# A transformer layer on one core: a product of zeros in idle ramp units, and the second FFN product with tokens on partitions

### What is the reference?

```python
xn = _modulate(_layernorm(x, ln1_w, ln1_b), shift_a, scale_a)
q, k, v = ...                                  # 256 -> 256 each, 16 heads of 16
attn = softmax(einsum('bhqd,bhkd->bhqk', q, k) / sqrt(hd))
x = x + (attn_out @ wo + bo)
xn = _modulate(_layernorm(x, ln2_w, ln2_b), shift_f, scale_f)
h = gelu(xn @ w1 + b1)
x = x + (h @ w2 + b2)
```

### What does the change do?

Two things are changed. In the ramp, each unit that has no side work gets one product of zeros (128x128 by 128x512 float32, into the bank that later collects the weighed values) behind its four maxima and its scores. In the FFN, `Y` is now one item for each 128 tokens: the hidden activations are the stationary operand and w2 moves, 256 columns wide, so that tokens come out on partitions. `Z`, its transposes, and ScalarE's copy to `mlp_out_t` are gone; VectorE adds the PSUM tile to x directly, 128x256 at a time. The bias b2 is broadcast to all partitions by a DMA and added to x by GpSimd.

```diff
         PIECES = {"T": 1, "Q": 2, "K": 2, "V": 2, "turn": 1, "out": 1, "A": 1, "O": 2, "N": 1, "H": 1,
-                  "Y": FC, "Z": 1}
-        ON_VECTOR = ("turn", "out", "O", "Z")
+                  "Y": FC}
+        ON_VECTOR = ("turn", "out", "O", "Y")
...
         def outputs(tg, *chunks):
-            return [("Y", tg, c, f) for f in chunks for c in range(DC)]
+            return [("Y", tg, t, f) for f in chunks for t in range(4)]
...
         for tg in range(1, TG):
-            tail_work += (hidden(tg, 0, 1) + pieces(("Z", tg - 1, 0), ("Z", tg - 1, 1)) +
-                          hidden(tg, *range(2, FC)) + outputs(tg, *range(FC)))
-        tail_work += pieces(("Z", TG - 1, 0), ("Z", TG - 1, 1))
+            tail_work += hidden(tg, *range(FC)) + outputs(tg, *range(FC))
...
-            for tg in range(TG):
-                for pr in range(2):
-                    sp.wait_ge(*finished(("Z", tg, pr)))
-                    t = 4 * tg + 2 * pr
-                    sp.dma_start(out_tiles[:, t:t + 2, :], x_sb[:, t:t + 2, :]).then_inc(out_stored, 16)
+            for t in range(0, NT, 2):
+                sp.wait_ge(*finished(("Y", t // 4, t % 4 + 1)))
+                sp.dma_start(out_tiles[:, t:t + 2, :], x_sb[:, t:t + 2, :]).then_inc(out_stored, 16)
...
+            def add_b2(b):
+                pool.wait_ge(xhat2_ready, TB * (b + 1))
+                for t in range(TB * b, TB * (b + 1)):
+                    nc.gpsimd.tensor_tensor(x_sb[:, t, :], x_sb[:, t, :], b2_all[:, :], ALU.add).then_inc(b2_added, 1)
...
             for tg in range(TG):
                 if tg == 2:
+                    add_b2(0)
                     root2(1)
                 for c in range(DC):
                     split(("N", tg, c))
+            add_b2(1)
...
-                elif kind == "Y":
-                    _, tg, c = item
-                    f, feats = piece, slice(c * P, (c + 1) * P)
+                else:
+                    _, tg, t = item
+                    f, tokens = piece, slice(t * P, (t + 1) * P)
                     pe.wait_ge(hid_ready, tg * FC + f + 1)
-                    last = three_products(to, (w2_high[:, f, feats], w2_low[:, f, feats]),
-                                          (hid_high[:, f, :], hid_low[:, f, :]), f == 0, f == FC - 1)
+                    last = three_products(to[:, 0:D], (hid_high[:, f, tokens], hid_low[:, f, tokens]),
+                                          (w2_high[:, f, :], w2_low[:, f, :]), f == 0, f == FC - 1)
                     if f == FC - 1:
-                        last.then_inc(act_psum, 1)
-                else:
-                    _, tg, pr = item
-                    pe.wait_ge(*finished(("Y", tg, DC - 1)))
-                    for t in range(2):
-                        for c in range(DC):
-                            at = (2 * pr + t) * P
-                            last = nc.tensor.transpose(to[:, t * D + c * P:t * D + (c + 1) * P],
-                                                       mlp_out_t[:, c, at:at + P], ident[:, :])
-                    last.then_inc(dve_psum, 1)
+                        last.then_inc(dve_psum, 1)
...
+                if s < 0 and not side_work[s]:
+
+                    zero_sums(1)
...
-                elif kind == "Y":
-                    if which and part == 0:
-                        act.wait_ge(dve_psum, place["Z", which - 1, 1])
-                    nc.scalar.activation(mlp_out_t[:, part, :], src, ACT.Identity,
-                                         bias=cols[:, B2 + part:B2 + part + 1]).then_inc(act_done, 1)
...
-                    t = 4 * which + 2 * part
-                    nc.vector.tensor_tensor(x_sb[:, t:t + 2, :], src.rearrange("p (t d) -> p t d", d=D),
-                                            x_sb[:, t:t + 2, :], ALU.add).then_inc(dve_done, 1)
+                    t = 4 * which + part
+                    dve.wait_ge(b2_added, t + 1)
+                    nc.vector.tensor_tensor(x_sb[:, t, :], src[:, 0:D], x_sb[:, t, :], ALU.add).then_inc(dve_done, 1)
...
             for tg in range(1, TG):
+                for t in range(4):
+                    read_bank(("Y", tg - 1, t))
                 for f in range(FC):
                     split_hidden(tg, f)
-                    if f == 3:
-                        for pr in range(2):
-                            read_bank(("Z", tg - 1, pr))
-            for pr in range(2):
-                read_bank(("Z", TG - 1, pr))
+            for t in range(4):
+                read_bank(("Y", TG - 1, t))
```

More of the change, by code:

```diff
@@ L16 @@
 TERMS = [(0, 0), (0, 1), (1, 0)]
-LN_W, LN_B, BT, COND, BQ, BK, B1, B2, BV = (0, 12), (2, 14), (4, 16), 8, 20, 22, 24, 32, 34
-NFIRST, NCOLS = 12, 36
+LN_W, LN_B, BT, COND, BQ, BK, B1, BV = (0, 12), (2, 14), (4, 16), 8, 20, 22, 24, 32
+NFIRST, NCOLS = 12, 34
 def layer_program(nc, x, cond, ln1_w, ln1_b, ln2_w, ln2_b, wq, bq, wk, bk, wv, bv, wo, bo,
@@ L84, in layer_program @@
         bo_all = sb("bo_all", [P, D], F32)
+        b2_all = sb("b2_all", [P, D], F32)
         ident = sb("ident", [P, P], F32)
@@ L114, in layer_program @@
         hid_full = sb("hid_full", [P, 4, 512], F32)
-        mlp_out_t = sb("mlp_out_t", [P, DC, 512], F32)
-        sb("rest_of_parts", [P, 1024], F32)
+        sb("rest_of_parts", [P, 2048], F32)
         wt_sb = attn0[:, :, :].rearrange("p t d -> p (t d)").rearrange("p (l c n) -> p l c n", l=2, c=DC)
@@ L150, in layer_program @@
         rsum_ready = sem("rsum_ready")
-        bo_added, w_high_made, w_split = sem("bo_added"), sem("w_high_made"), sem("w_split")
+        bo_added, b2_added, w_high_made, w_split = sem("bo_added"), sem("b2_added"), sem("w_high_made"), sem("w_split")
         stats2_step, var2_ready, std2_ready, rstd2_ready = (
@@ L391, in _ @@
             for at, vec in ((LN_W[1], ln2_w), (LN_B[1], ln2_b), (BT[1], bt_ffn), (BQ, bq), (BK, bk),
-                            (B1, b1), (B2, b2), (BV, bv)):
+                            (B1, b1), (BV, bv)):
                 load_rows(other_rows, at - NFIRST, vec, other_rows_in)
@@ L417, in _ @@
                     load_head(sp, p, h)
-            sp.dma_start(bo_all[:, :], bo.partition_broadcast(P)).then_inc(bo_in, 16)
+            for dst, src in ((bo_all, bo), (b2_all, b2)):
+                sp.dma_start(dst[:, :], src.partition_broadcast(P)).then_inc(bo_in, 16)
             sp.dma_start(wo_sb[:, :, :], wo.rearrange("(c k) n -> k c n", k=P)).then_inc(wo_in, 16)
@@ L430, in _ @@
                         load_head(sp, p + SLOTS, h)
-            for tg in range(TG):
-                for pr in range(2):
-                    sp.wait_ge(*finished(("Z", tg, pr)))
-                    t = 4 * tg + 2 * pr
-                    sp.dma_start(out_tiles[:, t:t + 2, :], x_sb[:, t:t + 2, :]).then_inc(out_stored, 16)
-            sp.wait_ge(out_stored, 16 * 2 * TG)
+            for t in range(0, NT, 2):
+                sp.wait_ge(*finished(("Y", t // 4, t % 4 + 1)))
+                sp.dma_start(out_tiles[:, t:t + 2, :], x_sb[:, t:t + 2, :]).then_inc(out_stored, 16)
+            sp.wait_ge(out_stored, 16 * NT // 2)
         @block.gpsimd
@@ L471, in add_bo @@
             def add_bo(b):
-                pool.wait_ge(bo_in, 16)
+                pool.wait_ge(bo_in, 32)
                 pool.wait_ge(xhat_ready, TB * (b + 1))
@@ L540, in _ @@
             modulation(0)
-            pe.wait_ge(other_rows_in, 16 * 8)
+            pe.wait_ge(other_rows_in, 16 * 7)
             nc.tensor.transpose(psum[:, 6, 0:NCOLS - NFIRST], other_rows,
@@ L836, in _ @@
                     read_bank(("N", tg, c))
-            for c in range(DC):
-                read_bank(("Y", 0, c))
             for tg in range(1, TG):
@@ L841, in _ @@
                     gelu(tg, f)
-                for c in range(DC):
-                    read_bank(("Y", tg, c))
         @block.vector
```

### What did one profiled run look like?

The page is one execution under the profiler, slowest core; times in us unless marked ns, Lnnn a source line. Parts: engine busy times, 40 slices in busy tenths (PEclk is TensorE's granted clock), DMA queues, the critical chain, the costliest instruction groups (busy, mean ns, idle before and its releaser), DMA issues.

```text
span 532.0 us, 7841 instructions
## 1 busy us (share of the span) xinstructions
PE 517.6 (97%) x2880; PEld 248.8 (47%) x2880; DVE 407.8 (77%) x763; ACT 339.2 (64%) x624; POOL 90.2 (17%) x89
## 2 busy tenths in 40 slices
PE   8999999999999999999999999999999999999996
PEld 4664533333333333333234443333333378788885
DVE  7569979999997799999878999998991057535170
ACT  2441658787877778877777768988788851514131
POOL 3063960000002330000220006610000001600000
PEclk9998959999999999999999999999999999999999
DMA  8288201340421044043004404040000000011011
GB/s 277 54 117 196 81 1 16 47 60 2 62 36 25 1 61 61 4 57 51 11 10 52 60 2 59 3 60 2 1 1 1 1 2 0 1 39 41 0 41 39
DMA packets 12414, 21.75 MB, mean 41 GB/s; under 512 B 2261, under 2 KB 8825, under 8 KB 11897
## 3 DMA queue, kind: packets, MB, share of 16 engines
q1 hardware_dynamic: 11424, 20.01, 22.5%
q10 hardware_dynamic: 952, 1.25, 0.8%
HBM read 6.44 MB, written 2.10 MB: 16 GB/s over the span
## 4 chain that ended last, share of the span: by engine, by line
PE 86%; ACT 4%; DVE 3%; SPq 3%; DMA 1%; issue 1%; POOL 0%; ACTq 0%; DVEq 0%; POOLq 0%
PE psum L688 23%; PE psum L659 19%; PE psum L651 16%; PE psum L671 12%; PE psum L567 4%; SPq L350 3%; PE psum L609 3%; DVE neg_half L928 2%; ACT probs L776 2%; PE psum L591 2%; PE psum L519 2%; PE psum L578 1%; DMA stack<-parts 1%; ACT out_t L821 1%; PE psum L617 1%
## 5 line engine op out<-in xcount | busy, mean ns | idle before, releaser
L928 DVE TENSOR_REDUCE neg_half<-psum 128x1 f32<-128x512 f32 x512 | 320.2, 683 | 31.0 <-PE psum L659 26.9
L776 ACT ACTIVATE probs<-psum 128x512 f32<-128x512 f32 x512 | 269.9, 603 | 76.2 <-PE psum L671 76.1
L671 PE MATMUL psum<-stack 49*128 49x512 f32 x512 | 187.8, 458 | 1.3
L659 PE MATMUL psum<-stack 48*128 48x512 f32 x512 | 174.3, 446 | 3.5 <-ACT probs L776 2.5
L659 PEld LDWEIGHTS psum<-stack 48*128 48x128 f32 x512 | 81.3, 189 | 144.6 <-ACT probs L776 72.3
L688 PE MATMUL psum<-probs,v_sb 128*17 128x512 f32 x1024 | 137.3, 608 | 0.3 <-ACT probs L776 0.2
L671 PEld LDWEIGHTS psum<-stack 49*128 49x128 f32 x512 | 80.4, 188 | 34.2 <-ACT probs L776 27.8
L998 DVE CAST stack<-hid_full 128x512 fp32r<-128x512 f32 x32 | 14.8, 461 | 36.6 <-ACT hid_full L784 36.5
L651 PE MATMUL psum<-xn_of,w_high 128*128 128x512 f32 x128 | 41.4, 404 | 1.2 <-DVE x_sb L963 1.2
L784 ACT ACTIVATE hid_full<-psum,cols 128x512 f32<-128x512 f32 x32 | 21.7, 690 | 29.6 <-PE psum L651 29.6
L651 PE MATMUL psum<-stack,w_high 128*128 128x512 f32 x128 | 39.5, 390 | 0.0
(11 more groups left out here) (81 smaller groups left out, 376.7 us busy)
## 6 DMA issues: line engine op xcount, KB each, us to landing
stack<-parts SPq DMA_DIRECT2D x90, 128.0 KB, 4.4
w_sb<-in_L_cond_w SPq DMA_DIRECT2D x2, 1024.0 KB, 7.8
out_dram<-x_sb SPq DMA_DIRECT2D x8, 256.0 KB, 2.3
x_sb<-in_x SPq DMA_DIRECT2D x3, 512.0 KB, 7.3
stack<-parts SPq DMA_DIRECT2D x9, 64.0 KB, 2.4
x_sb<-in_x ACTq DMA_DIRECT2D x1, 512.0 KB, 3.5
attn<-in_L_cond_wt_attn ACTq DMA_DIRECT2D x1, 512.0 KB, 6.7
attn<-in_L_cond_wt_ffn SPq DMA_DIRECT2D x1, 512.0 KB, 8.0
```

What stands on the lines that cost most here:

```text
L659: nc.tensor.matmul(psum[:, bank["M", unit, side, h], :], stack_side(p, h, KS, 0)[:, qc * P:(qc + 1) * P], stack_side(p, h, KS, 1)[:, side ...
L671: nc.tensor.matmul(psum[:, bank["E", step, j], :], stack_side(p, h, KS + 1, 1)[:, kc * P:(kc + 1) * P], queries[:, half, :, :], start=True ...
L776: nc.scalar.activation(probs[:, step % PROBS, j, :], psum[:, bank["E", step, j], :], ACT.Exp, scale=SCALE).then_inc(act_done, 1)
L928: nc.vector.tensor_reduce(neg_half[:, p % 2, side, TB * h + qc:TB * h + qc + 1], psum[:, bank["M", unit, side, h], :], axis=AX_X, op=ALU.m ...
```

### How long did it take before?

| | us |
|---|---|
| median of 3 runs (lowest, highest) | 533.8 (533.05, 536.08) |
| the profiled execution, by its own time | 533.8 |
| its span in the trace | 532.0 |
| TensorE busy | 517.6 (97%) |
| VectorE busy | 407.8 (77%) |
| ScalarE busy | 339.2 (64%) |
| GpSimd busy | 90.2 (17%) |

### What was predicted before the run?

The prediction took TensorE to set the pace where both edits act. Ramp -4.6, products +1.9, transposes -2.6 and end -2.6 gave -7.9 us: 525.2 us, range 520 to 530.

### Faster or slower?

The kernel now needs 0.81% less time.

| | before | after |
|---|---|---|
| median, us (lowest, highest) | 534.57 (533.05, 536.08; 5 runs) | 530.35 (529.74, 531.03; 5 runs) |
| ratio to before, 95% interval | | 0.9919 [0.9894, 0.9943] |
| span of the profiled execution, us | 532.0 | 528.6 |
| mean granted clock in it | 0.984 | 0.997 |

What follows compares the result with a forecast made beforehand.

Steps and rivals of the forecast that it cites:

- The failed step: Ramp: a product of zeros in units -9, -8, -3, -2 and -1 costs nothing and saves 4.6 us if the clock stays up.
- The clock part: Ramp: products of zeros fill TensorE's gap before the slice at clock 0.5, so that the clock stays up.
- three steps and part of a fourth: Ramp: with the clock up, three steps shrink by 1.44 us each and part of a fourth by about 0.3.
- The FFN: FFN, nearly all TensorE: 1.9 us more for products, 2.6 less for transposes, 2.6 less at the end.
- some 0.7 more for a bank: FFN: a wait for a bank that Z caused may go too, some 0.7 us, outside the sum.
- Twice as many weight loads: FFN, Y: loads hide almost wholly behind 256 columns; 384 x 0.12 = 46.1 us against 44.2, 1.9 us more.
- The rival: FFN, Y: loads do not overlap 256-column matmuls; 0.234 us a product, 46 us more, near 569 us; chance of slower 0.08.
- The transposes behind the product: FFN: the transposes go, 0.88 us a group, three times, 2.6 us less.
- At the end: End of kernel: ScalarE's 1.38 us, last transposes' 0.88 us and half of VectorE's last addition (0.3 us) go: 2.6 us less.

### Why was the prediction half wrong?

The measured gain, 534.57 to 530.35 us with ratio 0.9919 [0.9894, 0.9943], comes from the FFN edit. With only that edit the kernel took 530.74 us (ratio 0.9918 [0.9887, 0.9950]); with only the products of zeros in the ramp it took 534.74 us against 534.67 (ratio 1.0002 [0.9983, 1.0021]). The prediction had 8.6 us of gain, 4.6 of them from the ramp. In the traces the FFN edit is worth 3.45 us; the rest of the 4.2 us between the medians lies within the interval, and the profiled execution of the kernel before was 0.8 us under its median.

**The failed step: products of zeros in the ramp keep the clock up, at no cost, and so save 4.6 us.** The clock part came true at the place that it was about: TensorE's granted clock was at half (1.2 GHz) from 64.2 to 77.9 us before and at full speed there after. The 4.6 us did not come, and the trace shows three reasons. They are read from the starts of VectorE's reductions. A unit is one round of four such reductions, of score maxima, and takes 2.63 us in later steps at full clock. Units with negative numbers are the ramp, which has no weighing of values.

- *Size of the gain.* From the start of unit 0 to that of unit 3 it took 11.61 us at half clock and 8.32 us at full: 3.3 us less, where 4.6 was forecast. The forecast had three steps and part of a fourth shrink, by 1.44 us each. Two did: units 1 and 2 took 4.08 and 4.28 us before and 2.63 and 2.84 after. Unit 0 took 3.25 us at half clock, not 4.07, and 2.85 at full. Units -2 and -1, the first at half clock, took 2.39 us each at either clock, as VectorE still set their pace.
- *Cost of the zeros.* They are free in units that have only maxima (2.40 us with them and without). In the two units that also form scores they cost 0.93 us (2.52 + 3.19 us against 2.39 + 2.39). There TensorE's work is about 1.7 us of maxima and scores plus 1.0 us of zeros, and ScalarE, which has to free the banks of the scores, stands idle for 0.9 us of each.
- *A new dip.* TensorE waits in the ramp for ScalarE, at the end of a chain that begins with a DMA: 0.85 us before, from 51.7 to 52.5 us, and 2.46 us after, from 50.9 to 53.3 us. It came 0.8 us sooner, as the clock no longer fell at 47.2 us, and the data came 0.8 us later. The clock then fell at 55.5 us for 3.4 us, now under products that are on the path. That unit took 4.77 us, where it takes 3.15 to 3.16 at full clock: 1.6 us. In two other kernels with zeros ahead of this wait it was 2.16 and 2.30 us long, the clock fell at 55.4 and 56.8 us for 3.4 us, and the unit took 4.31 and 4.66 us: 1.2 and 1.5 us lost. With the zeros left out of the whole ramp the wait was 1.00 us and the clock did not fall there. With two more products of zeros put into the wait it was 0.69 us, the clock stayed up in the profiled execution and unit 3 began 1.3 us earlier than with the change as it was. So the loss is the dip's, and the wait as its cause fits all six profiled executions; but two of four runs with the wait filled still had a mean clock of 0.997 and not 1.000.

The ledger for the two profiled executions up to unit 3: +0.41 us up to the first unit, +0.37 up to unit -5, +1.6 for the new dip, +0.93 for the zeros, -3.3 for the dip that is gone. The sum is 0.0, and that is chance, since the first two terms are not the zeros' doing. The 0.41 us arose ahead of every changed product, where the clock at the very start was up later than before (three products of zeros took 3.89 us against 3.15). Both together match the lateness of the DMA at the head of the chain: it was issued 0.34 us later and took 4.37 us against 3.90. Of the other four kernels two, with the load of b2 and without it, had 4.09 and 4.06 us, and two with it 4.37 and 4.68, so whether that added load slows it stays open. The dip at 47.2 us cost nothing on this path, for TensorE waited behind it anyway. The ramp edit by itself is thus worth 1.6 + 0.93 - 3.3 = 0.8 us less in this pair, which the interval of the runs with that edit alone (0.9 us less to 1.1 us more) neither shows nor excludes.

The 13.7 us of half clock also are not what every execution has. The mean granted clock of 22 runs of the kernel before was 0.976 to 0.990, and with the FFN edit alone the profiled execution had 6.8 us of it at this place. One profile gave the forecast a fixed price for something that varies.

The Trainium skill, page "TensorE: Matmul & The Clock Gate", section "Terms", puts the penalty of a throttled stretch at its length times the share of speed lost. By that rule, as an estimate, the dip of 13.7 us would cost 6.8 us and the one of 3.4 us 1.7 us. Here the first cost 3.3 us and the second, under products that nothing hides, 1.6 us (1.2 and 1.5 us in two other kernels). The measurements are near the rule where TensorE set the pace through most of the dip, and they decide where it didn't.

**The FFN: 3.3 us less, and some 0.7 more for a bank.** That was the forecast. Measured: 3.45 us less behind attention (132.77 to 129.32 us from the start of the last reduction of the maxima to the end). The mechanism held, and the sizes of the terms made up for each other: +2.5 for the products, -2.6 for the transposes, -0.8 for the bank, -3.2 at the end, and +0.7 that was not foreseen.

- Twice as many weight loads, each behind a product of 256 columns, were forecast at 0.12 us apiece. The trace has them 0.120 us apart (three products from 524.71 to 525.07 us), so the loads are hidden, although the record of one is 192 ns long. The rival, that load and product would add up to 0.234 us and the kernel to 569 us, is refuted. The price before was a little lower than the average of 0.230 us that the forecast took (three in 0.68 us, 0.227 each, for the second FFN product; three in 0.70 us for the first), so the edit cost 384 x 0.120 - 192 x 0.227 = 2.5 us and not 1.9. The section "LDWEIGHTS (loading the stationary operand)" of the same page of the Trainium skill has loads last as long as their columns take at 1.2 GHz, an estimate of 107 ns for 128; the distance of 0.120 us leaves room for that. The nearest that the traces have to a load by itself are products of two columns, which came 0.119 us apiece.
- The transposes behind the product and the wait for their bank: 1.4 us less between the first product behind the transposes of the second half's normalised tokens and the last product of all. Of the 2.5 us for the products 2.0 lie in that stretch, so transposes and wait together saved 3.4 us: 2.6 for three groups of transposes at 0.87 to 0.88 us, as forecast, and 0.8 for the wait, where 0.7 was forecast.
- At the end: from the end of the last product to the end of the span 6.25 us before and 3.08 after, 3.2 us less where 2.6 was forecast.
- Not foreseen: the transposes of the second half's normalised tokens took 2.63 us in place of 1.97, as they now wait for ScalarE (0.79 us in the chain) to read the bank before. That four banks are held by the second product in place of two is the likely reason; it was not tried.

### What carries over to other kernels?

Before filling an engine's idle time to keep its clock up, ask three things that decided this case: whether the low clock was on the path (13.7 us at half clock lengthened it by only 3.3), whether the filler stands where another engine is the slower one (0.93 us where it did not), and whether the time won opens a wait further on behind which the clock falls again (1.6 us). Price the dip unit by unit, by the distance between the same instructions at each clock, and look at several runs, since its length varies. In the FFN, turning the product so that its output comes out in the layout of the residual cost twice the weight loads, which 256 moving columns hid, and saved the transposes, one engine's copy and, above all, the serial steps at the end (3.2 us).

### What did the runs show of the hardware?

- A higher granted clock went with a shorter time within one kernel, but not from one kernel to the next. The 22 runs of the kernel before had 531.7 and 531.8 us at 0.990 and 538.2 us at 0.976. With the zeros alone the mean clock went from 0.984 to 0.994 (medians) and the time from 534.67 to 534.74 us.
- float32r products of 128x128 by 128x256 follow each other every 0.120 us, each with its own weight load; those of 512 columns every 0.227 us. Halving the columns cost 6% in this pair.
- The granted clock fell about 2 us after an idle stretch of 2.46 us, when TensorE was at work again, and stayed at half for 3.4 us; with 1.7 us of products of zeros in that stretch it did not fall in the profiled execution. It fell in the same way after waits of 2.16 and 2.30 us in two other kernels, and not after waits of 0.69 to 1.00 us. Such a wait is not needed, though: in the kernel before it fell at 47.2 and 64.2 us with no idle stretch of TensorE over 0.4 us in the records of the 10 us ahead.
